# Moving query/key splitting and sums between engines and DMA in a convolution, attention and expert kernel

## What was changed

- Query and key weights share one stationary tile. One product per chunk and half gives high and remainder rows of both; ScalarE writes them all as half precision to `parts`, VectorE subtracts to get the remainders, and nine DMA signals later (six copies for the queries, three for the keys) they lie in the tiles of queries and keys.
- The sum of the normalized tokens over the images is one adding DMA per image from GpSimd's queue instead of four additions on GpSimd.
- The rest of 64 keys of each query chunk is added on VectorE instead of GpSimd.
- The padded image and the convolution's signs are half precision (high part and remainder) instead of four-byte; signs carry a factor of 1/512, and the scale of the normalization makes up for it.
- 24 blocks of exponentials are held instead of 16, and the positions in the timeline are others. A round still makes a visit (TURN stays 1).

```diff
-HELD, SUMS = 16, 8
+HELD, SUMS = 24, 8
-SUM_LAG, APPLY_LAG = 1.22, 3.72
+SUM_LAG, APPLY_LAG, REST_LAG = 2.7, 2.81, 18.08
-PROJ_AT, PROJ_STEP = 12.23, 3.3
+PROJ_AT, SPREAD_AFTER = 5.24, 5.89
-BORDER, LAST_MAX = 58.0, 9.34
+BORDER, LAST_MAX = 66.45, -5.16
...
-ACT_LAG = 0.9
+ACT_LAG = 0
...
-        conv_st = sb("conv_st", [P, 4, 3, P], F32R)
-        wq_st, wk_st = sb("wq_st", [P, 4, U]), sb("wk_st", [P, 4, U])
+        conv_st = sb("conv_st", [P, 4, 3, P], F16)
+        qk_st = sb("qk_st", [P, 4, U])
-        pad = sb("pad", [P, HW + 2, PADW], F32R)
+        pad = sb("pad", [P, HW + 2, PADW], F16)
+        parts = sb("parts", [P, 2, HALF], F16)
... SyncE
+                    elif kind == "spread":
+                        sp.wait_ge(m_used, place.m(place.after))
+                        q_hi, k_hi, q_lo, k_lo = (slice(j * U, (j + 1) * U) for j in range(4))
+                        for j, part in enumerate((q_hi, q_lo, q_hi)):
+                            for h in range(2):
+                                sp.dma_start(by_chunk(qs[par], slice(j * U, (j + 1) * U))[:, h], parts[part, h, :].rearrange("p (c i) -> p c i", i=QW)).then_inc(qk_ready, 16)
+                        for j, part in enumerate((k_hi, k_hi, k_lo)):
+                            sp.dma_start(ks[par][j * U:(j + 1) * U, 0:S], parts[part].rearrange("p h n -> p (h n)")).then_inc(qk_ready, 16)
... GpSimd
-                        if r + 1 == ROUNDS:
-                            add.then_inc(sum_part, 1)
-                            gp.wait_ge(p_ready, im.count(QC * KB, first + 4))
-                            gp.wait_ge(sum_part, im.count(QC * (ROUNDS + 1), rounds + c + 2))
-                            rest = slice(0, S - BLOCKS * P)
-                            add = gp.tensor_tensor(into[rest], into[rest], probs[rest, HELD, :], ALU.add)
...
-                        gp.tensor_tensor(piece(feat, q), piece(feat, q), piece(xn2, q), ALU.add).then_inc(feat_ready, 1)
+                        if q + 1 == CH:
+                            gp.wait_ge(xn2_ready, im.count(CH, CH))
+                            wait(gp, feat_ready, im.count(16, 0))
+                            gp.dma_start(feat[:, 0:HALF], xn2[:], accum_op=ALU.add).then_inc(feat_ready, 16)
... VectorE
-                            v.tensor_tensor(dst, src, dst, ALU.subtract).then_inc(m_used, 1)
+                            q, h = a
+                            part = parts[2 * U:, h, q * CW:(q + 1) * CW]
+                            dve.wait_ge(part_hi, im.count(2 * CH, 2 * q + h + 1))
+                            v.tensor_tensor(part, m_bank[place.bank()][2 * U:, 0:CW], part, ALU.subtract).then_inc(m_used, 1)
+                    elif kind == "rest":
+                        c, = a
+                        rest, at = slice(0, S - BLOCKS * P), ((c + 1) * TURNS_OF - 1) % (SUMS // TURN) * TURN + TURN - 1
+                        dve.wait_ge(p_ready, im.count(QC * KB, (c + 1) * KB))
+                        dve.wait_ge(sum_ready, im.count(QC * TURNS_OF, (c + 1) * TURNS_OF))
+                        v.tensor_tensor(psum[rest, at, :], psum[rest, at, :], probs[rest, HELD, :], ALU.add).then_inc(rest_ready, 1)
... ScalarE
-                            s.activation(proj_cols((qs, ks)[n // 2][par], slice(0, KS), q, n), src, ACT.Copy).then_inc(part_hi, 1)
+                            s.activation(parts[:, h, q * CW:(q + 1) * CW], m_bank[place.bank()][:, 0:CW], ACT.Copy).then_inc(part_hi, 1)
... TensorE
                         if (b, m) == (0, 0):
-                            pe.wait_ge(m_used, place.m(place.use))
+                            pe.wait_ge(qk_ready, im.count(16 * PARTS, PARTS * 16))
...
-                        pe.wait_ge(sum_ready, im.count(QC * ROUNDS, c * ROUNDS + TURN * g + TURN))
+                        if g + 1 == TURNS_OF:
+                            pe.wait_ge(rest_ready, im.count(QC, c + 1))
+                        else:
+                            pe.wait_ge(sum_ready, im.count(QC * TURNS_OF, c * TURNS_OF + g + 1))
...
-                        h, weights = n % 2, (wq_st, wk_st)[n // 2]
-                        mm(m_bank[place.bank()][:, 0:CW], weights[rows].rearrange("p r u -> p (r u)"), xn[rows, q * CW:(q + 1) * CW], start=True, stop=True).then_inc(m_done, 1)
+                        mm(m_bank[place.bank()][:, 0:CW], qk_st[rows].rearrange("p r u -> p (r u)"), xn[rows, q * CW:(q + 1) * CW], start=True, stop=True).then_inc(m_done, 1)
```

More of the change, by code:

```diff
@@ L42 @@
 KS = 3 * U
+PARTS = 9
 MR = 4
@@ L52 @@
 SHIFT_UNIT = 2048.0
+PAD_UNIT = 512.0
 EXPONENT, HALF_BIAS, INVERSE_BIAS = 0x7F800000, 0x1FC00000, 0x7F000000
@@ L68 @@
 SLOT = QC * BLOCKS
+TURNS_OF = ROUNDS // TURN
 VISITS = SLOT // VISIT
-HELD, SUMS = 16, 8
+HELD, SUMS = 24, 8
 THIRD = 2 * (-(-QW // GROUP))
@@ L73 @@
 VALUE_AFTER = HELD - VISIT
-VISIT_AT, DOOR = 0.0, 1
-SUM_LAG, APPLY_LAG = 1.22, 3.72
[L76 to L79, removed]
-PROJ_AT, PROJ_STEP = 12.23, 3.3
-VALUES_AT = (50.8, 58.0)
-BORDER, LAST_MAX = 58.0, 9.34
-ROW_AFTER = (1.2, 2.2, 3.2, 3.6)
-FETCH_AT, STORE_AT = 60.89, 113.0
+VISIT_AT, DOOR = 0, 1
+SUM_LAG, APPLY_LAG, REST_LAG = 2.7, 2.81, 18.08
+GATHER_AFTER, PROJECT_AFTER, DIVIDE_AFTER, DIVIDE_STEP = -0.51, 0.6, 0.05, 0.05
+STATS_AT, STATS_STEP, PAD_AT, PAD_STEP = 75.86, 2.15, 120.44, 18.75
+PREPARE_AT = (2.06, 4.28, 7.28, 11.02, 12.75, 15.03, 20.36, 28.54, 31.61, 34.77, 37.8, 41.52)
+NORMS_AT = (73.7, 76.5, 79.78, 83.31, 85.67, 88.75, 98.15, 105.7)
+PROJ_AT, SPREAD_AFTER = 5.24, 5.89
+VALUES_AT = (50.8, 59.85)
+BORDER, LAST_MAX = 66.45, -5.16
+ROW_AFTER = (1.2, 2.2, 3.02, 3.46)
+FETCH_AT, STORE_AT = 53.07, 122.32
 def visit_at(n):
@@ L121, in timeline @@
         order.append((c * BLOCKS + BLOCKS - 0.3, "attend", "score", (c, BLOCKS)))
-        for r in range(ROUNDS):
-            order.append((c * BLOCKS + GROUP * (r + 1) - 0.5 + SUM_LAG, "attend", "sum", (c, r)))
+        order.append((c * BLOCKS + BLOCKS + REST_LAG, "attend", "rest", (c,)))
+        for g in range(ROUNDS // TURN):
+            order.append((c * BLOCKS + VISIT * (g + 1) - 0.5 + SUM_LAG, "attend", "sum", (c, g)))
         for g in range(ROUNDS // TURN):
@@ L127, in timeline @@
         order.append((at + GATHER_AFTER, stage, "gather", (c,)))
-        at += VISIT if c else 2 * VISIT
+        at += PROJECT_AFTER
         if stage == "attend" and at >= SLOT:
             at, stage = at - SLOT, "norms"
-        order.append((at + 0.05, stage, "project", (c,)))
+        order.append((at, stage, "project", (c,)))
         order += [(at + DIVIDE_AFTER + DIVIDE_STEP * n + lag, stage, "divide", (c, n)) for n in range(4)]
@@ L145, in timeline @@
             order.append((at + APPLY_LAG, "prepare", "apply", (q,)))
-            order += [(at + PROJ_AT + PROJ_STEP * (n // 2) + 0.01 * (n % 2), "prepare", "proj", (q, n)) for n in range(4)]
+            order += [(at + PROJ_AT + 0.01 * h, "prepare", "proj", (q, h)) for h in range(2)]
+            if q == CH - 1:
+                order.append((at + PROJ_AT + SPREAD_AFTER, "prepare", "spread", ()))
     order += [(beside_visit(VALUES_AT[n]) + lag, "prepare", "values", (n,)) for n in range(2)]
@@ L236, in slot @@
                     uses[stage, kind, args] = len(uses)
+                elif kind == "spread":
+                    after[stage, kind, args] = uses[stage, "proj", (CH - 1, 1)] + 1
                 elif kind == "blockmax":
@@ L266, in attention_phase @@
         block, pair = sb("block", [P, P]), sb("pair", [P, P])
-        eps5, turned_to = sb("eps5", [P, 1]), sb("turned_to", [P, 1])
-        conv_st = sb("conv_st", [P, 4, 3, P], F32R)
-        wq_st, wk_st = sb("wq_st", [P, 4, U]), sb("wk_st", [P, 4, U])
+        eps5, pad_eps, turned_to = sb("eps5", [P, 1]), sb("pad_eps", [P, 1]), sb("turned_to", [P, 1])
+        conv_st = sb("conv_st", [P, 4, 3, P], F16)
+        qk_st = sb("qk_st", [P, 4, U])
+        wq_st, wk_st = (qk_st[:].rearrange("p (a n) u -> p n a u", n=2)[:, n] for n in range(2))
         wv_st = sb("wv_st", [P, 2, U])
@@ L324, in attention_phase @@
             sem(n) for n in ("conv_done", "mean_done", "sq_ready", "var_done", "rstd_ready", "xn_ready", "base_ready"))
-        sum_part, sum_ready = sem("sum_part"), sem("sum_ready")
+        sum_part, sum_ready, rest_ready = sem("sum_part"), sem("sum_ready"), sem("rest_ready")
         m_done, part_hi, m_used = sem("m_done"), sem("part_hi"), sem("m_used")
@@ L331, in attention_phase @@
         row_ready = [sem(f"row_ready{r}") for r in range(NMR)]
+        qk_ready = sem("qk_ready")
         s_done, p_ready, o_done, o_saved, proj_done, divided = (sem(n) for n in ("s_done", "p_ready", "o_done", "o_saved", "proj_done", "divided"))
@@ L335, in attention_phase, with by_chunk @@
         t2_stored, x2_stored = [sem(f"t2_stored{j}") for j in range(2)], sem("x2_stored")
[L337 to L342, removed]
+        def by_chunk(tile, part):
+            return tile[part, 0:S].rearrange("p (c a i) -> p a c i", a=2, i=QW)
         def turn_view(at, size):
@@ L368, in _ @@
```

(76 more changed lines are left out.)

## The program it belongs to

```python
x = x + conv3x3(groupnorm(x), sign(weight))        # padding 1
t = tokens(x)                                      # 3136 x 64
n = layernorm(t)
Q, K, V = n @ W_q, n @ W_k, n @ W_v                # 32 wide
w = softmax(Q @ K.T / sqrt(32))                    # 3136 x 3136
t = t + (w @ V) @ W_o + b_o + n
n2 = layernorm(t)
gate = softmax(mean_over_images(n2) @ Wr + br)     # 8 experts
t = t + sum_e gate[e] * expert_e(n2)               # three layers with batchnorm and relu
```

## Where the time went without the edit

| | |
|---|---|
| median of 3 runs | 6947.04 us (6941.26 to 6948.65) |
| span of the profiled execution | 6947.9 us |
| busy: TensorE / GpSimd / VectorE / ScalarE | 6511.7 / 5480.8 / 5098.1 / 4385.8 us |
| second phase, from about 5920 us on | 1028 us |
| exponentials of scores (L695) | 6400, 200 per image |
| of these between 2000 and 3500 us | 1699, so 8.5 images |

### Its profile

One profiled execution on the slowest core, in us unless ns is written; L12 is line 12 of the kernel. 1 busy time (PEld: TensorE's weight loads), 2 busy tenths in 40 slices (PEclk: granted clock), 3 DMA queues, 4 the chain that ended last, 5 costly groups with the idle time before them and its releaser, 6 DMA issues. The chain is left out here.

```text
span 6947.9 us, 134742 instructions
## 1 busy us (share of the span) xinstructions
PE 6511.7 (94%) x50614; PEld 2527.3 (36%) x50614; DVE 5098.1 (73%) x9427; ACT 4385.8 (63%) x9744; POOL 5480.8 (79%) x5746
## 2 busy tenths in 40 slices
PE   6999999999999999999999999999999997999999
PEld 2333333333333333333333333333333332444443
DVE  6877777777777777777777777777777762666665
ACT  2566666666666666666666666666666664666665
POOL 3889999989989999999989999989899995222232
PEclk8999999999999999999999999999999997999999
DMA  1011111111111111110011111111100001444443
GB/s 31 15 24 24 24 25 24 24 24 24 24 24 24 24 24 24 24 24 18 21 24 24 24 24 24 24 24 24 24 23 19 17 11 48 104 105 104 106 106 93
DMA packets 239720, 248.61 MB, mean 36 GB/s; under 512 B 164584, under 2 KB 222320, under 8 KB 234976
## 3 DMA queue, kind: packets, MB, share of 16 engines
q1 hardware_dynamic: 226784, 214.29, 12.7%
q0 software_dynamic: 12288, 25.71, 1.8%
HBM read 162.30 MB, written 77.18 MB: 34 GB/s over the span
## 5 line engine op out<-in xcount | busy, mean ns | idle before, releaser
L695 ACT ACTIVATE probs<-bank 128x392 f32<-128x392 f32 x6400 | 2793.8, 497 | 1660.9 <-PE bank L748 1649.3
L542 DVE TENSOR_REDUCE part_max<-bank 128x1 f32<-128x448 f32 x5600 | 3175.4, 611 | 450.4 <-PE bank L741 440.6
L450 POOL TENSOR_TENSOR psum<-psum,probs 128x392 f32<-128x392 f32 x2048 | 2083.5, 1017 | 324.5 <-ACT probs L695 35.8
L447 POOL TENSOR_TENSOR psum<-probs 128x392 f32<-128x392 f32 x2048 | 2088.0, 1020 | 158.3 <-ACT probs L695 147.9
L741 PE MATMUL bank<-ks,qs 96*128 96x448 f16 x5600 | 2012.6, 360 | 119.7 <-DVE part_max L542 102.8
L757 PE MATMUL bank<-probs,vs 128*32 128x392 f32 x12288 | 1788.3, 512 | 142.4 <-POOL psum L450 89.1
L748 PE MATMUL bank<-qs,ks 98*128 98x392 f16 x6400 | 1825.6, 334 | 36.4 <-ACT probs L695 33.6
L759 PE MATMUL bank<-psum,ones 128*32 128x392 f32 x4096 | 1761.0, 512 | 0.0
L741 PEld LDWEIGHTS bank<-ks,qs 96*128 96x128 f16 x5600 | 541.5, 97 | 1613.2 <-DVE part_max L542 1073.2
L1068 ACT ACTIVATE h<-l_bank,xin 128x392 f32<-128x392 f32 x1024 | 637.9, 673 | 416.4 <-PE l_bank L1162 416.4
L748 PEld LDWEIGHTS bank<-qs,ks 98*128 98x128 f16 x6400 | 603.6, 98 | 745.2 <-ACT probs L695 306.4
(11 more groups left out here) (150 smaller groups left out, 6182.8 us busy)
## 6 DMA issues: line engine op xcount, KB each, us to landing
xin<-in_x_dram SPq DMA_DIRECT2D x64, 784.0 KB, 8.3
xs<-x_dram SPq DMA_DIRECT2D x512, 98.0 KB, 2.6
xpk<-in_x_dram SPq DMA_DIRECT2D x64, 392.0 KB, 12.5
t_dram<-t SPq DMA_DIRECT2D x32, 784.0 KB, 3.4
x_dram<-xn SPq DMA_DIRECT2D x32, 784.0 KB, 5.1
res<-t_dram SPq DMA_DIRECT2D x256, 98.0 KB, 2.7
out_dram<-fin POOLq DMA_DIRECT2D x256, 98.0 KB, 2.8
qs<-row_parts SPq DMA_DIRECT2D x1536, 0.2 KB
```

What stands on the lines that cost most here:

```text
L447: gp.tensor_tensor(into, one, two, ALU.add).then_inc(sum_part, 1)
L450: add = gp.tensor_tensor(into, into, three, ALU.add)
L542: v.tensor_reduce(part_max[:, b, m:m + 1], m_bank[place.bank()][:, 0:MW], AX.X, ALU.max).then_inc(m_used, 1)
L695: s.activation(probs[:, held(c, k), :], s_bank[n % 3][:, 0:2 * QW], ACT.Exp, scale=scale).then_inc(p_ready, 1)
```

## Timing with the edit

Change in run time: +2.5%.

The changed kernel takes 7123.86 us (median of 4 runs, 7114.18 to 7130.24) against 6945.81 us beside it: ratio 1.0252, 95% interval 1.0239 to 1.0264, slower by 2.5%. The profiled execution has a span of 7120.9 us. Nearly all of the difference lies in the first phase: the last exponential of scores starts at 5983.2 us against 5814.1 before, 169 of the 173 us between the two profiled spans.

What follows compares the result with a forecast made beforehand. The prediction took GpSimd as the limiter, TensorE close behind. Between TensorE's 6 us (least) and GpSimd's 12 us (most) it took 10 us per image over 32 images, 320 us, expert phase unchanged: 6630 us, range 6520 to 6770 us.

Steps and rivals of the forecast that it cites:

- fall into the slack that the later border leaves: New copies before the row maxima: said to take several us per image, but to cost no time behind the later border.
- The rival that the prediction named: Nine DMAs and remainder chain land after the border, stopping TensorE once per image, 12 us or more: about 7010 us; slower 0.07.
- GpSimd as the limiter: Attention pipeline: GpSimd was taken to limit the kernel, nearer its limit than its busy share says, with TensorE close behind.
- 12 us of work taken away: GpSimd, per image: eight rest additions (9.4 us) and four image-sum additions (4.1 us) go, a DMA issue comes back; some 12 us.
- The 1.5 us put down in that sum for the DMA's issue: GpSimd, per image: issuing the DMA that replaces the image-sum additions was said to add back perhaps 1.5 us.
- The stops for late sums: TensorE's waits for GpSimd's sums: holding 24 blocks instead of 16 was to make them shorter; no size given.
- near zero: VectorE: giving up eight remainders and taking eight rest sums was said to change its work by near zero.
- TensorE's own terms: TensorE, per image: half of the projections, about 4 us, and part of the convolution, 2 us, go; 6 us in all.
- the 2 us estimated: TensorE's convolution: part of its 81.3 us was to go, an estimated 2 us per image.

## Review

### Why the prediction was wrong

It forecast 6630 us, 10 us less per image; the kernel took 7123.86 us against 6945.81 us, 5.6 us more per image (178 us over 32). The table has the mean of 20 images, from the 1600th to the 5600th exponential of scores in each trace, in us per image: the time from one image to the next, how long TensorE is busy and stands still in it, and how much of the busy time falls where the granted clock is 0.50 (1.2 GHz).

| kernel | per image | busy | still | busy at 1.2 GHz |
|---|---|---|---|---|
| before | 177.7 | 167.8 | 9.9 | 3.3 |
| as changed | 183.3 | 166.9 | 16.4 | 11.0 |
| changed, copies of query and key parts issued earlier | 177.2 | 165.1 | 12.1 | 6.5 |
| changed, row maxima ending sooner | 181.1 | 164.2 | 16.8 | 6.2 |
| changed, both of these | 174.5 | 162.2 | 12.2 | 1.6 |
| before, with the two reliefs of GpSimd alone | 175.8 | 167.4 | 8.3 | 1.7 |

**The main cause: the copies of query and key parts reach TensorE too late.** The prediction gave these nine copies several us, but counted them as nothing, since they would "fall into the slack that the later border leaves" (the border is the position from which the row maxima of the next image, which need these copies, are computed). They don't. In the image read in the trace, the last remainder was ready at 2227.23 us, but SyncE issues its DMAs in order, and eight copies of row maxima stood before the new ones, which began at 2234.77. Nine issues of about 0.66 us and a landing of 3.3 us later TensorE, which could have begun at 2238.8, began at 2243.69. The stop came once in every image (40.8 us in 8 of them). With the nine copies moved ahead of the eight, and nothing else, the kernel took 6935.75 us: 188 us less than as changed, and level with before (6943.24 us). The step that failed weighed the copies against the positions in the timeline, but left out their place in the issuing queue and the 6 us that their issue takes.

**A stop costs more than its length.** In the stop read, the granted clock was 1.00 until it began, fell to 0.50 a little over 1 us into it and stayed there for the first 6.3 us of work behind it, which would be about 3.1 us at 2.4 GHz. The Trainium skill ("TensorE: Matmul & The Clock Gate", section "HAM oscillation — how this bites in real kernels") describes this shape, a wait for DMA after which the next matmuls start at the low clock; the trace agrees, with 0.50 from 2240 to 2250 us. That stop and its slow work would make 8 us per image, but it was one of the dearer ones. On average, with the copies issued earlier, TensorE stands 4.3 us less per image and is busy 1.8 us less, as 4.5 us less of its work runs at 1.2 GHz: together 6.1 us, where the run times say 5.9.

**The rival that the prediction named was the outcome, at a price that came near by luck.** It said that the copies and the remainders ahead of them might land after the border and stop TensorE once per image, to 7010 us, and gave a slower kernel a chance of 0.07. The mechanism was right, the chance too small. The 7010 us fit a stop of 12 us against 10 us saved; read as worded, 12 us beyond what is saved, it would be some 7330 us. Measured were 5.9 us for the late copies, against a saving of only 2.8 us (6852.1 us with both faults of the timeline put right, against 6943.24 us). And a second loss was left out: the row maxima of the next image now end behind the last scores, where TensorE has nothing else and waits for each reduction, and the clock falls again (0.50 from about 2175 us, after some 4 us of little work). With the maxima ending beside the last scores and the copies still late the kernel took 7051.46 us, 72 us less, 2.3 us per image. By the table TensorE stands no less there (16.8 against 16.4 us); what went is 4.8 us of work at 1.2 GHz, and TensorE is busy 2.7 us less. Such falls were not new: the kernel before has 3.3 us of such work per image.

**"GpSimd as the limiter" was the wrong reading, and the gain's size hung on it.** GpSimd's rounds of 2.14 us and its 91% busy share made it look full, so that 12 us of work taken away would come back as time. But TensorE stood directly for GpSimd's sums only 29.1 us in 8.5 images, 3.4 us each. On the kernel before, the image sum by adding DMA alone (some 3 us less of GpSimd's busy time per image) gave 6943.75 against 6946.47 us, no measurable change. Adding DMA and rest sums on VectorE together, well placed, gave 6884.82 against 6947.63 us: 2.0 us per image, not 12. The 12 were too many as a term too: GpSimd's busy time fell by 8.4 us per image. The 1.5 us put down in that sum for the DMA's issue had no row behind them; it took 0.88 us. The stops for late sums, which holding 24 blocks instead of 16 was to shorten, went from 29.1 to 0.5 us in that kernel, which still holds 16; no run changed the number of blocks alone.

**VectorE's "near zero" was not zero.** It gave up eight remainders of some 0.56 us per image and took eight rest sums, which lasted 0.83 us each, 2.1 us more; its busy time rose from 138.0 to 141.1 us per image in the changed kernel.

**TensorE's own terms** were about right in sum. Projections fell from 8.2 us per image (35.0 and 30.7 us over eight) to 3.7 (31.6 over 8.5), 4.5 where 4 were forecast. The convolution gave less than the 2 us estimated: a matmul took 0.212 us of busy time before (81.3 / 384) and 0.204 after (83.2 / 408; part of that ran at the low clock), and 0.187 with both faults put right, which is 1.2 us per image. But the prediction took this work for time, and not all of it was: with both faults put right TensorE is busy 5.6 us less per image than before, and an image is 3.3 us shorter, as the idle time grew from 9.9 to 12.2 us. Against the kernel before with GpSimd's reliefs alone, which differs in positions too, it is busy 5.2 us less and an image is only 1.3 us shorter. The largest part of the idle time is now for VectorE's row maxima (44.2 us in 1500, before 26.6). That VectorE's reductions set the pace there is read from the waits; no run took work off VectorE.

### What to carry to other kernels

When work moves to DMA on an engine's queue, follow that queue in order: what stands ahead, how long each issue takes and when the last one lands, against the moment when the consumer needs it; here one place in the queue was worth 188 us of 7124. The Trainium skill ("DMA: Bandwidth & Descriptors", section "Rules for kernel authors") adds that spreading DMAs over issuing engines brings no bandwidth but does save issue time; no run here tried that. Before calling a busy engine the limiter, add up what the engine at the end waits for it: here 3.4 us per image, and the gain was 2.0 us where the busy share had suggested 12.

### What was not expected of the hardware

The size of a copy hardly mattered to its issue: eight row copies of at most 0.2 KB took 4.88 us, six of 98 KB 4.02 us and three of 196 KB 1.90 us, 0.61 to 0.67 us each. The clock fell not only in a full stop: some 4 us at the slot's end in which TensorE was busy 0.14, 0.12, 0.66 and 0.66 us of each microsecond were followed by 0.50. And a wait in one engine's fixed order is passed on dearly: one of eight rest sums per image, placed at the end of VectorE's slot (the stretch of the timeline for one image) instead of in the next, changed the kernel from 6884.82 to 7156.41 us.
